# A mixture-of-experts decoder layer: the order of the work between routing and the first expert's tile

## The diff under test

SyncE writes the first expert's tail before it loads any bound, and then loads two bounds; each further one is loaded when an expert's first tile and the next expert's tail have been issued. The other engines load all sixteen as before. The split of the third expert's weights, which ScalarE and VectorE did between the stages, moves into the first tile of the first expert. The 18 products over a tile of zeros that TensorE ran behind the count are dropped.

```diff
+        def inner_bound(engine, e):
+
+            return engine.value_load(t_inner[0:1, e:e + 1], min_val=0, max_val=MAX_TILES - EXPERTS)
+
         def inner_bounds(engine):
 
-            return [0] + [engine.value_load(t_inner[0:1, e:e + 1], min_val=0, max_val=MAX_TILES - EXPERTS)
-                          for e in range(1, EXPERTS + 1)]
+            return [0] + [inner_bound(engine, e) for e in range(1, EXPERTS + 1)]
...
                 if e < EXPERTS - 1:
                     write_tail(e + 1)
+                if e + 3 <= EXPERTS:
+                    inner.append(inner_bound(sp, e + 3))
                 if 2 <= e < EXPERTS - 4:
...
-            inner = inner_bounds(sp)
             write_tail(0)
+            inner = [0, inner_bound(sp, 1), inner_bound(sp, 2)]
             for w in range(4):
                 sp.wait_ge(scatter[w].sem, scatter[w].at(SEQS // 4 - 1))
...
                 tile(begin + e, lambda k: evict_last(begin + e - 1, e - 1, k),
-                     (e + 2, (e + 2) % 4) if 1 <= e < EXPERTS - 2 else None)
+                     (e + 2, (e + 2) % 4) if e < EXPERTS - 2 else None)
...
-            for quarter in range(4):
-                split_w(2, 2, quarter)
             for k in range(2 * BLOCKS):
                 dve.drain().then_inc(y_out.sem, 1)
...
-                tile(begin + e, u, (e + 2, (u + 2) % 4, (e + 2) // 4) if 1 <= e < EXPERTS - 2 else None)
+                tile(begin + e, u, (e + 2, (u + 2) % 4, (e + 2) // 4) if e < EXPERTS - 2 else None)
...
             act.wait_ge(store.sem, store.at(SEQS - 1))
-            split_w(2, 2, 0)
             act.wait_ge(tiling.sem, tiling.at(0))
...
-            def keep_clock(i, times):
-
-                if isinstance(i, int) and i >= SEQS + 2:
-                    for _ in range(times):
-                        pe.matmul(banks[0], ones_bf[:], fill_bf[:], start=True, stop=True)
-
...
-                    keep_clock(i, 18)
```

## What the kernel has to compute

```python
logits = hidden_states @ router_w + router_b
probs = jax.nn.softmax(logits, axis=-1)
topw, topi = jax.lax.top_k(probs, K)          # K = 4 of E = 16
topw = topw / jnp.sum(topw, axis=-1, keepdims=True)
...
hmid = jax.nn.gelu(x @ w1e + b1e, approximate=False)
return (acc + (hmid @ w2e + b2e) * ce[:, None], None)   # for every expert
```

## The kernel as it stood

| | |
|---|---|
| median of 3 runs | 964.17 us (960.86 to 966.33) |
| the profiled execution | 961.91 us |
| its span | 960.1 us |
| TensorE busy | 889.2 us, 93% |
| VectorE busy | 652.3 us, 68% |
| ScalarE busy | 600.6 us, 63% |
| GpSimd busy | 477.3 us, 50% |
| mean granted TensorE clock | 0.965 |

### Profiler output for the unedited kernel

The page is one execution under the profiler, slowest core; times in us unless marked ns, Lnnn a source line. Parts: engine busy times, 40 slices in busy tenths (PEclk is TensorE's granted clock), DMA queues, the critical chain, the costliest instruction groups (busy, mean ns, idle before and its releaser), DMA issues.

```text
span 960.1 us, 26440 instructions
## 1 busy us (share of the span) xinstructions
PE 889.2 (93%) x7066; PEld 845.5 (88%) x7067; DVE 652.3 (68%) x2022; ACT 600.6 (63%) x1731; POOL 477.3 (50%) x687
## 2 busy tenths in 40 slices
PE   9999979999999999993498999999999999999995
PEld 6899968888988988982398999999999999999995
DVE  7888865788888888886166855566565665664553
ACT  4555544777777777765186865676676666765562
POOL 3232211155555545557145556555656656555664
PEclk9999998999999999995599999999999999999998
DMA  5800001233333333325276855675565755645554
GB/s 188 245 1 0 1 22 35 65 105 119 112 111 107 113 107 109 115 90 171 89 190 141 201 93 79 140 147 81 90 145 91 180 98 92 129 77 91 78 90 51
DMA packets 114750, 100.52 MB, mean 105 GB/s; under 512 B 31152, under 2 KB 106048, under 8 KB 114688
## 3 DMA queue, kind: packets, MB, share of 16 engines
q1 hardware_dynamic: 87712, 61.77, 22.8%
q0 software_dynamic: 26976, 38.03, 21.5%
HBM read 52.83 MB, written 46.92 MB: 104 GB/s over the span
## 4 chain that ended last, share of the span: by engine, by line
PE 45%; DVE 11%; DMA 9%; issue 6%; DVEq 5%; ACT 5%; POOL 3%; ACTq 1%; SPq 1%; POOLq 0%
PE psum L1283 31%; DMA out_rows<-e_y,e_idx 8%; PE psum L1479 3%; PE psum L1408 3%; PE psum L1381 2%; PE psum L1385 2%; DMA xt_rows<-routed_rows 1%; DVEq L942 1%; DVE res L944 1%; DVE x_am L933 1%; DVEq L931 1%; DVE x_ncs L906 1%; PE psum L1505 1%; PE psum L1383 1%; POOL routed_rows L643 1%
## 5 line engine op out<-in xcount | busy, mean ns | idle before, releaser
L657 POOL DMA_INDIRECT out_rows<-e_y,e_idx x144 | 240.7, 1672 | 46.2 <-issue 45.7
L1283 PE MATMUL psum<-e_xh,w_parts 128*128 (+1 forms) x1152 | 243.9, 285 | 2.1 <-DVE e_xl L987 2.1
L1283 PE MATMUL psum<-w_parts,e_hh 128*128 128x256 f32 x1152 | 227.3, 287 | 5.3 <-DVE e_hl L993 5.0
L1222 ACT ACTIVATE e_h<-psum,e_b 128x256 f32<-128x256 f32 x288 | 134.3, 474 | 146.1 <-PE psum L1283 121.9
L1283 PEld LDWEIGHTS psum<-e_xh,w_parts 128*128 128x128 f32 x1152 | 195.6, 193 | 2.6 <-issue 2.6
L1283 PEld LDWEIGHTS psum<-w_parts,e_hh 128*128 128x128 f32 x1152 | 176.2, 189 | 8.0 <-DVE e_y L1012 5.1
L1283 PE MATMUL psum<-e_xl,w_parts 128*128 (+1 forms) x576 | 163.6, 284 | 0.0
L1283 PE MATMUL psum<-w_parts,e_hl 128*128 128x256 f32 x576 | 161.6, 280 | 0.0
L643 POOL DMA_INDIRECT routed_rows<-pay,r_dst x128 | 126.1, 986 | 45.2 <-issue 44.9
L987 DVE TENSOR_TENSOR e_xl<-psum,e_xh 128x512 f32 (+1 forms) x73 | 50.5, 691 | 110.8 <-ACT e_xh L1215 110.7
L993 DVE TENSOR_TENSOR e_hl<-e_h,e_hh 128x256 fp32r<-128x256 f32 x288 | 114.3, 422 | 14.4 <-ACT e_hh L1229 11.6
(11 more groups left out here) (209 smaller groups left out, 1854.1 us busy)
## 6 DMA issues: line engine op xcount, KB each, us to landing
xt_rows<-routed_rows SPq DMA_DIRECT2D x73, 256.0 KB
w_in<-w SPq DMA_DIRECT2D x32, 512.0 KB, 5.4
routed_rows<-pad SPq DMA_DIRECT2D x16, 288.0 KB, 2.8
res<-x SPq DMA_DIRECT2D x16, 256.0 KB, 2.9
c_t<-ctx_t SPq DMA_DIRECT2D x32, 128.0 KB, 2.1
c_x<-ctx_t SPq DMA_DIRECT2D x128, 32.0 KB
out_rows<-res SPq DMA_DIRECT2D x32, 128.0 KB
xt_meta<-routed_rows SPq DMA_DIRECT2D x73, 32.0 KB
```

Source lines behind the costliest of these rows:

```text
L657: pool.indirect_dma_start(out, bass.IndirectOffsetOnAxis(ap=e_idx[n][k][:], axis=0), e_y[n][k][:], None, compute_op=ALU.add).then_inc(adde ...
L1222: act.activation(e_h[:, m], ps_hid[m], ACT.Gelu, bias=e_b1[:, u, m:m + 1]).then_inc(hidden_s[m].sem, 1)
L1283: mm = pe.matmul(out_, a, b, start=(first and n == 0), stop=(last and n == len(todo) - 1))
```

## On the chip

The edit hardly moved the run time (-0.30%).

The changed kernel took 961.54 us (median of 19 runs, 958.41 to 964.31), the kernel before 963.94 us beside it (19 runs, 960.15 to 969.19). The ratio is 0.997, with a 95% interval from 0.9958 to 0.9982: a little faster, clear of the noise. By the ratio that is 2.9 us (0.3% of 964), by the two medians 2.4 us, where 6.5 were forecast. In a second set of runs, with the kernel before beside it again, the ratio was 0.9952 (0.9933 to 0.9970), or 4.6 us.

What follows compares the result with a forecast made beforehand. The prediction took SyncE's queue to bound TensorE's start, then GpSimd's last scatter; transposes start near 465.4 instead of 472.24 us, 6.8 less, with 0.3 charged for the split: 964.17 - 6.8 + 0.3 = 957.7 us, range 953.5 to 962.5.

Steps and rivals of the forecast that it cites:

- What bounds the start: Ahead of the first tile: SyncE's sixteen register loads before the first tail write keep TensorE waiting, transposes at 472.24 us.
- When the rows come: First expert's rows: last scatter issued at 459.26 us, row load near 462.3, rows arriving near 465.1.
- When the other engines are ready: Bound loads ahead of the first tile: TensorE, VectorE and ScalarE start at 456.9 us, done between 463 and 466.
- The products over zeros ahead of the loads: TensorE's queue before the first tile: ready by 463 to 466 us only because the 18 products are gone.
- The split in the first tile: Third expert's split costs VectorE 2.55 us, now in the first tile, where gaps leave a charge of 0.3 us.
- The clock: First tile starts at the low clock, granted 0.50, with or without the products over zeros; their loss costs little.
- The whole moves up: Work behind the first tile's start moves up whole: 964.17 - 6.8 + 0.3 = 957.7 us.

## Looking back

### Why the prediction was wrong

**What bounds the start.** The prediction said that SyncE's queue, sixteen register loads ahead of the first tail write, keeps TensorE waiting in the kernel before, and that was right: with SyncE's old order alone put back the kernel took 964.86 us, a ratio of 1.0008 to the kernel before, and the whole gain was gone.

**When the rows come.** It put the rows' arrival at 465.1 us, 8.2 us behind the ready counts, with the last scatter as the bound. Measured were 7.4 us (463.58 against 456.22), with 2.44 us for the last scatter from issue to landing where the sum had 2.96, the 0.96 of its issue and 2 more. This term was near enough, and a little too cautious.

**When the other engines are ready.** This is the step that failed, and the main cause of the outcome. The prediction took GpSimd's idle time of 6.31 us as the price of sixteen loads, and put TensorE, VectorE and ScalarE between 463 and 466 us. But that idle time began only behind GpSimd's last scatter, and its loads had been running beside the scatters since 456.9. TensorE's sixteen loads take 11.5 us, 0.72 us each, and the transposes start as they end, 11.6 us behind the counts and 4.25 us behind the rows. So the start moved by 3.8 us instead of the 6.8 that the sum has. The trace of the kernel before already held the price: SyncE's sixteen loads ran from 456.9 to 466.3 us there, and TensorE's own from 456.9 to 468.0, only 4.2 us ahead of its first transposes at 472.24. With half of the loads on TensorE, VectorE and ScalarE moved off from ahead of the first tile, the first transposes came 7.3 us behind the counts, right at the rows' arrival, and the kernel took 954.39 us, ratio 0.9903 (0.9876 to 0.9929).

**The products over zeros ahead of the loads.** The same step said that TensorE would be ready only because these products are gone. That was wrong as well: TensorE's loads began at 456.9 us in the kernel before, while the products ran from 455.3 until 461.5, and with the products put back into the changed kernel its first tile started 11.6 us behind the counts all the same. The Trainium skill, in the table at the head of "TensorE: Matmul & The Clock Gate", gives the engine's queue a depth of 64 entries; no run here shows that depth, but the 18 products would fit in it, and the loads ran while some of them still waited.

**The split in the first tile.** The third expert's split, moved there, was charged 0.3 us. No cost shows: from the end of the second tile's transposes to its first products it took 1.65 us after and 1.63 before, so ScalarE and VectorE were no later for it. With the split put back ahead of the stage, the first products came 0.9 us later, since VectorE's loads then start behind it, and in that one profile nothing was left of the lead at the seventh tile; in the whole time (959.1 us, ratio 0.9953) no difference can be told.

**The clock.** The prediction said that the first tile starts at the low clock either way. It did, at 0.50, and full clock came back 5.9 us behind the first transposes, against 8.3 before. From the first transposes to the third's it took 11.6 us after and 12.3 before, so some 0.7 us are gained there. What it did not foresee is a second fall to 0.50 behind the wait for the sixth tile's rows, from 501.1 to 504.5 us, 1.5 us of time, in all five profiles of kernels without the products over zeros and in none of three with them. The Trainium skill says in Part 1 of "TensorE: Matmul & The Clock Gate" that how much work runs at the low clock varies from run to run; the traces agree, with the clock's return 5.9 and 5.6 us behind the first transposes in two profiles of the changed kernel.

**The whole moves up.** The prediction let the work behind move up by all of the start. At the seventh tile the lead was 3.2 to 3.5 us (in the first profile 3.8 of start, 0.7 of clock, less 1.5 for the fall, and 0.5 in the wait for the sixth tile's rows), and the measured gains are 2.9 us (ratio 0.997) and 4.6 us (0.9952). In the one pair of profiles that was first at hand the way from the seventh tile to the last took 433.1 us after and 429.2 before, and hid the lead; a second profile of the changed kernel took 430.6. TensorE's idle time on that way was 4.7 us in the one profile before and 6.2 to 9.8 us in the seven others. It was longest with SyncE's old order put back, where the start was as late as before and SyncE loaded no bound during the tiles. So these longer waits also come without an earlier start and without SyncE's later loads; what makes them is not shown.

### What to carry to other kernels

When one wait is taken from a chain, look at every other engine's queue in the same stretch, register loads too: here sixteen loads of 0.7 us on TensorE ended 4.3 us ahead of the old start and so became the new bound. An idle time says how long an engine waited since its last instruction, not what the work in its queue costs; that is read from the first and last start of the queue's own instructions. And a gain of a few microseconds is set against the spread of single executions first: landmarks counted from a common event, such as the tile counts, showed it where two spans did not.

### What the runs showed of the hardware

- Register loads take different times on different engines: sixteen took 11.5 us on TensorE, 10.9 on VectorE, 9.8 on GpSimd and 9.7 on ScalarE in the kernel after (loads, register operations and assertions together).
- TensorE's sequencer executes loads beside products that are still queued: in the kernel before the loads began at 456.9 us, and 18 products ran from 455.3 until 461.5 us.
- Eighteen products over zeros that end 7 to 11 us ahead of the first tile go with the clock's staying up: it was full through the wait for the sixth tile's rows in three profiles with them, and in five without them it fell to 0.50 for 3.4 us, 33 to 36 us behind the first tile's start. Why is not shown.
